# Fixed instruction orders of five engines, from one slot table to a table for each engine and batch

## What was changed

The three slot tables go. Each of the five engines gets a table for each of the eight batches with a place of every stage (9600 places to a batch), and emits its stages sorted by batch times 9600 plus place. Batches 3 to 5 have nearly the same tables; 0, 1, 2, 6 and 7 have others. The tables were filled by a walk in which an engine takes the oldest stage that can begin. Stages that were one piece (the normalisation statistics, the division of a share) are now several. The ring gets 16 places, the peaks write their scratch output to `near_row`, the transposed masks pass through `work` instead of `score`, masks 0 to 3 are enough for the first half of batch 0's steps, and semaphores of loads and stacks are split by half. Which engine does which mask additions is as before. Cut to its core:

```diff
-RING = 12
+RING = 16
-JOBS = {
-    "turn_x0": -49, "turn_x1": -39, "query0": -29, "key0": -26, ...
-AT = {
-    "load_x": [-79], "moments_x": [-62, -57], "rstd_x": [-63, -57], "shift_x": [-57, -52], "apply_x": [-55, -51],
...
+PLACES = 9600
+TENSOR = ({}, {
...
+    3: {
...
+        "turn_x": [-8107, -5269],
+        "query": [-5145, 3165],
+        "turn_context": [10046, 13982],
+        "turn_hidden": [13671, 18683],
+        "near_row": [22515, 23708],
+        "share": [25857, 26322, 27498, 27651, 30150, 30288, 30583, 30815],
...
+    7: {
...
+        "turn_context": [9902, 13328],
+        "turn_hidden": [12907, 15904],
+        "near_row": [17765, 17897],
+        "share": [19204, 19386, 19830, 20012, 20556, 20738, 21005, 21187],
...
+VECTOR = ({}, {
+    0: {
+        "probs": [0, 300, 600, 900, 1200, 1500, 1800, 2100, 2400, ...
+        "stats_x": [-3053, -2928],
+        "edges": [-2126, -1894, -1665, -1423, -985, -751, -532, -306],
...
+    7: {
...
+        "peaks": [16404, 16573, 16722, 16892, 17046, 17201, 17349, 17537],
+        "leaky": [17947, 18017, 18086, 18288, 18421, 18558, 18692, 18829, 18971, ...
...
+HIDE_HERE = {6: (1, 3, 5, 7, 9, 11, 13, 15), 7: (1, 3, 5, 7, 9, 11, 13, 15)}
+def in_order(engine):
+    found = [(b * PLACES + place, name, k, b) for b in range(BATCHES)
+             for name, places in table_of(engine, b).items() for k, place in enumerate(places)
+             if name != "hide" or here(engine, b, k)]
+    return [item[1:] for item in sorted(found, key=lambda item: item[0])]
+TURNS = [item for item in in_order("tensor") if item[0] in IN_WORK and not (item[0] == "share" and item[1] % PAIR)]
...
-            for i, n in slots():
-                at(i, n)
+            for name, k, b in in_order("vector"):
+                if name == "probs":
...
+                        if b == 0 and step % CHUNKS == 0:
+                            dve.wait_ge(masks_made, TILES * (step // CHUNKS + 1))
...
-                if n == RING:
-                    dve.wait_ge(work_done[bank_of("share1", g)], count_of("share1", g))
+                    if j == 0:
...
+                        if b:
+                            used = ("share", half * TILES + TILES - 1, b - 1)
+                            dve.wait_ge(work_done[bank_of(*used)], count_of(*used))
...
-                    out=ring[:, SCRATCH:SCRATCH + 2, :].rearrange("p a n -> p (a n)"), in0=to_row[:, :], in1=see[:, t, :],
+                        out=near_row[:, :], in0=to_row[:, :], in1=see[:, k, :], scale=1.0, scalar=-3e38, op0=ALU.add,
...
+                if name == "load_x":
...
+                    sp.wait_ge(work_done[bank_of("turn_x", k, b - 1)], count_of("turn_x", k, b - 1))
+                    sp.wait_ge(h_stored[k], b * 16)
+                    sp.dma_start(x_in[:, k], half_of(x_half, b, k)).then_inc(x_loaded[k], 16)
```

More of the change, by code:

```diff
@@ new lines @@
+GPSIMD = ({}, {
+    0: {
+        "gather": [6315, 6315, 6639, 7228, 7732, 8352, 8930, 9538, 9538, 10824, 11378, 11946, 12476, 12974, 13433,
+            14283],
+        "rstd_x": [-2834, -2680],
+        "residual": [1474, 14712],
+        "beta": [1005, 14879],
+        "rstd_y": [11668, 16224],
+        "gamma": [12143, 16794],
+        "x1": [12299, 17205],
+        "rstd_z": [12779, 17723],
+        "hide": [23486, 24076, 24242, 24419, 24567, 24727, 24940, 25504, 25560, 25610, 25714, 26110, 26201, 26818,
+            27409, 27520],
+        "add_x1": [26992, 27628, 30911, 31515],
+        "add_below": [27362, 27907, 31182, 31590],
+        "diagonal": [-156],
+    },
+    1: {
+        "gather": [6241, 6241, 6908, 7502, 7880, 8420, 9032, 9775, 9775, 10898, 11093, 11930, 12318, 13668, 13940,
+            14223],
+        "rstd_x": [-8848, -8448],
+        "residual": [9955, 14001],
+        "beta": [9537, 14061],
+        "rstd_y": [11227, 16191],
+        "gamma": [11721, 16715],
+        "x1": [11829, 17130],
+        "rstd_z": [13133, 17541],
+        "hide": [23252, 23514, 23663, 24287, 24416, 24566, 24872, 25443, 25839, 26195, 26359, 26918, 27571, 27768,
+            27958, 28080],
+        "add_x1": [27473, 28417, 30766, 31515],
+        "add_below": [27724, 28533, 30905, 31850],
+    },
+    2: {
+        "gather": [6549, 6549, 7287, 7705, 8752, 9015, 9672, 10196, 10196, 10812, 11385, 11853, 12488, 12888, 13506,
+            13760],
+        "rstd_x": [-15063, -13887],
+        "residual": [9935, 14226],
+        "beta": [9495, 14371],
+        "rstd_y": [11227, 15614],
+        "gamma": [11760, 16056],
+        "x1": [12039, 16356],
+        "rstd_z": [13092, 17149],
+        "hide": [23252, 23514, 23663, 24287, 24416, 24566, 24872, 25443, 25839, 26195, 26359, 26918, 27571, 27768,
+            27958, 28080],
+        "add_x1": [27473, 28417, 30766, 31515],
+        "add_below": [27724, 28533, 30905, 31850],
+    },
+    3: {
+        "gather": [6875, 6875, 7361, 8092, 8455, 8649, 9005, 9631, 9631, 10812, 11326, 11866, 12488, 12888, 13506,
+            13760],
+        "rstd_x": [-12148, -11490],
+        "residual": [10069, 14226],
+        "beta": [9890, 14371],
+        "rstd_y": [11201, 15614],
+        "gamma": [11760, 16056],
+        "x1": [12018, 16356],
+        "rstd_z": [13092, 17149],
+        "hide": [23252, 23514, 23663, 24287, 24416, 24566, 24872, 25443, 25839, 26195, 26359, 26918, 27571, 27768,
+            27958, 28080],
+        "add_x1": [27473, 28417, 30766, 31515],
+        "add_below": [27724, 28533, 30905, 31850],
+    },
+    4: {
+        "gather": [6875, 6875, 7361, 8092, 8455, 8649, 9005, 9631, 9631, 10812, 11326, 11866, 12488, 12888, 13506,
+            13760],
+        "rstd_x": [-10296, -9145],
+        "residual": [10069, 14226],
+        "beta": [9890, 14371],
+        "rstd_y": [11201, 15614],
+        "gamma": [11760, 16056],
+        "x1": [12018, 16356],
+        "rstd_z": [13092, 17149],
+        "hide": [23252, 23514, 23663, 24287, 24416, 24566, 24872, 25443, 25839, 26195, 26359, 26918, 27571, 27768,
+            27958, 28080],
+        "add_x1": [27473, 28417, 30912, 31464],
+        "add_below": [27724, 28538, 31203, 31664],
+    },
+    5: {
+        "gather": [6875, 6875, 7361, 8092, 8455, 8649, 9005, 9631, 9631, 10812, 11326, 11866, 12488, 12888, 13506,
+            13760],
+        "rstd_x": [-9224, -9020],
+        "residual": [10069, 14226],
+        "beta": [9890, 14371],
+        "rstd_y": [11201, 15614],
+        "gamma": [11760, 16056],
+        "x1": [12018, 16356],
+        "rstd_z": [13092, 17149],
+        "hide": [23486, 24076, 24242, 24377, 24473, 24578, 24759, 25623, 25765, 26381, 26748, 27275, 27634, 27773,
+            27979, 28924],
+        "add_x1": [27580, 28506, 30676, 31340],
+        "add_below": [27716, 28702, 30907, 31418],
+    },
+    6: {
+        "gather": [6875, 6875, 7361, 8092, 8455, 8649, 9005, 9579, 9579, 10812, 11385, 11864, 12320, 13668, 13940,
+            14223],
+        "rstd_x": [-9224, -9020],
+        "residual": [9946, 14001],
+        "beta": [9801, 14061],
+        "rstd_y": [11227, 15881],
+        "gamma": [11764, 16459],
+        "x1": [12052, 16896],
+        "rstd_z": [13133, 17418],
+        "hide": [22207, 22207, 22510, 22510, 23259, 23259, 23401, 23401, 23611, 23611, 24031, 24031, 24303, 24303,
+            24856, 24856],
+        "add_x1": [24766, 25291, 25892, 26816],
+        "add_below": [24984, 25369, 25970, 26944],
+    },
+    7: {
+        "gather": [6191, 6191, 6707, 7400, 8277, 8655, 8994, 9596, 9596, 10409, 10802, 11345, 11963, 12306, 12754,
+            13165],
+        "rstd_x": [-9224, -9020],
+        "residual": [9373, 13515],
+        "beta": [9853, 13359],
+        "rstd_y": [10931, 14231],
+        "gamma": [11579, 14856],
+        "x1": [11823, 15017],
+        "rstd_z": [12434, 15469],
+        "hide": [18033, 18033, 18235, 18235, 18505, 18505, 18776, 18776, 19057, 19057, 19327, 19327, 19598, 19598,
+            19996, 19996],
+        "add_x1": [20127, 20403, 21086, 21535],
+        "add_below": [20216, 20482, 21164, 21614],
+    },
+})
@@ new lines @@
+SYNC = ({}, {
+    0: {
+        "load_x": [0, 0],
+        "store_h": [-2067, -2005],
+        "stack_query": [-1649, 1239],
+        "stack_key": [-1211, -14],
+        "load_residual": [-834, 14160],
+        "store_x1": [12542, 17319],
+        "load_x1": [13311, 13380, 27169, 27757],
+        "store_out": [27417, 27959, 31249, 31665],
+    },
+    1: {
+        "load_x": [-10562, -10498],
+        "store_h": [-7889, -7623],
+        "stack_query": [-5345, 3247],
+        "stack_key": [-3097, -646],
+        "load_residual": [8975, 13802],
+        "store_x1": [11938, 17226],
+        "load_x1": [21368, 21990, 27583, 29039],
+        "store_out": [27774, 28913, 30970, 31915],
+    },
+    2: {
+        "load_x": [-16900, -16746],
+        "store_h": [-13478, -12131],
+        "stack_query": [-3720, 3637],
+        "stack_key": [-2890, -379],
+        "load_residual": [8960, 13717],
+        "store_x1": [12213, 16485],
```

(210 more changed lines are left out.)

1452 lines of the change are left out of this document (939 added, 513 removed), and 14 rows, old and new, of tables (JOBS, READ_AFTER).

## The program it belongs to

```python
h = relu(layernorm(x))
# layer 0, 4 heads of 32
q, k, v = h @ Wq.T + bq, h @ Wk.T + bk, h @ Wv.T + bv
scores = clip(einsum('bhnd,bhjcd->bhnjc', q, k_in_chunks) / sqrt(32), -10, 10)
scores = where(adj_in_chunks == 0, -10, scores)
attn = softmax(scores, axis=-1)                 # within each chunk of 128
out = einsum('bhnjc,bhjcd->bhnd', attn, v_in_chunks) @ Wo.T + bo + h
x = x + layernorm(out) * gamma + beta
# layer 1
h = relu(layernorm(x))
Wh = h @ W
e = leaky_relu((Wh @ a1)[:, :, None] + (Wh @ a2)[:, None, :], 0.2)
e = where(adj > 0, e, -inf)
x = x + elu(softmax(e, axis=-1) @ Wh)
```

## Baseline

| | before |
|---|---|
| median of 3 runs | 904.6 us (904.54 to 905.9) |
| the profiled execution | 901.52 us |
| its span | 899.7 us |
| mean granted TensorE clock | 0.95 |
| PE busy | 750.4 us (83%) |
| DVE busy | 762.5 us (85%) |
| ACT busy | 593.6 us (66%) |
| POOL busy | 512.3 us (57%) |
| chain that ended last | DVE 41%, PE 28%, issue 13%, ACT 9%, POOL 7%, DMA 1% |

### Profiler output for the unedited kernel

The page is one execution under the profiler, slowest core; times in us unless marked ns, Lnnn a source line. Parts: engine busy times, 40 slices in busy tenths (PEclk is TensorE's granted clock), DMA queues, the critical chain, the costliest instruction groups (busy, mean ns, idle before and its releaser), DMA issues.

```text
span 899.7 us, 14629 instructions
## 1 busy us (share of the span) xinstructions
PE 750.4 (83%) x5031; PEld 429.3 (48%) x5031; DVE 762.5 (85%) x1348; ACT 593.6 (66%) x940; POOL 512.3 (57%) x478
## 2 busy tenths in 40 slices
PE   4799999988898998898899998898899887754644
PEld 2334444344454544464455545464356435644543
DVE  4877887898989988998989899998989896786783
ACT  6686787876867587767768676767865685235242
POOL 1301453463866667655866567755855487867443
PEclk9699999999999999999999999999999999766868
DMA  8413224202311223121321142121231201010101
GB/s 271 150 71 117 71 83 141 83 24 83 124 65 55 81 94 107 59 77 42 129 87 50 66 147 70 54 82 61 70 100 38 75 14 34 19 53 24 38 4 35
DMA packets 58648, 68.58 MB, mean 76 GB/s; under 512 B 5328, under 2 KB 35024, under 8 KB 58576
## 3 DMA queue, kind: packets, MB, share of 16 engines
q1 hardware_dynamic: 57568, 67.39, 22.3%
q10 hardware_dynamic: 1008, 0.26, 0.1%
HBM read 21.50 MB, written 12.58 MB: 38 GB/s over the span
## 4 chain that ended last, share of the span: by engine, by line
DVE 41%; PE 28%; issue 13%; ACT 9%; POOL 7%; DMA 1%; DVEq 0%; POOLq 0%; SPq 0%; ACTq 0%
DVE probs L854 14%; PE work L993 10%; DVE ring L756 6%; DVE ring L782 5%; PE ctx_ps L1035 4%; PE score L1022 4%; PE sum_ps L1041 4%; PE work L915 3%; DVE small L717 3%; DVE scaled L748 3%; ACT score L649 2%; POOL ring L464 2%; DVE small L722 1%; POOL h L494 1%; DVE inverse L832 1%
## 5 line engine op out<-in xcount | busy, mean ns | idle before, releaser
L854 DVE SCALAR_TENSOR_TENSOR probs<-score,cap 128x1024 f32<-128x1024 f32 x256 | 307.8, 1211 | 27.6 <-ACT score L649 27.4
L649 ACT ACTIVATE score<-score 128x1024 f32<-128x1024 f32 x256 | 257.5, 1011 | 61.5 <-PE score L1022 60.0
L514 POOL TENSOR_TENSOR gathered<-gathered,scaled 128x512 f32<-128x512 f32 x112 | 150.0, 1339 | 147.4 <-DVE scaled L748 147.4
L1022 PE MATMUL score<-query_stack,key_stack 128*128 128x512 f32 x512 | 190.6, 455 | 41.3 <-DVE probs L854 39.9
L464 POOL TENSOR_TENSOR ring<-ring,see_t 128x512 f32<-128x512 f32 x112 | 138.2, 1243 | 50.7 <-DVE ring L782 50.7
L993 PE MATMUL work<-wh,ring 128*128 128x129 f32 x1024 | 131.6, 288 | 40.0 <-ACT ring L572 38.4
L993 PEld LDWEIGHTS work<-wh,ring 128*128 128x128 f32 x1024 | 127.6, 204 | 48.8 <-issue 45.0
L1035 PE MATMUL ctx_ps<-probs,value 128*32 128x512 f32 x1024 | 137.7, 610 | 0.7 <-ACT context L657 0.7
L1041 PE MATMUL sum_ps<-probs,one_of 128*32 128x512 f32 x1024 | 135.1, 600 | 0.0
L782 DVE SCALAR_TENSOR_TENSOR ring<-near_row,wh,to_row 128x512 f32<-128x512 f32 x128 | 107.2, 853 | 27.3 <-ACT to_row L629 20.9
L1022 PEld LDWEIGHTS score<-query_stack,key_stack 128*128 128x128 f32 x512 | 79.5, 192 | 94.5 <-DVE probs L854 77.6
(11 more groups left out here) (99 smaller groups left out, 894.6 us busy)
## 6 DMA issues: line engine op xcount, KB each, us to landing
query_stack<-query_parts SPq DMA_DIRECT2D x64, 256.0 KB, 2.5
key_stack<-key_parts SPq DMA_DIRECT2D x64, 256.0 KB, 2.6
x_in<-in_x SPq DMA_DIRECT2D x16, 256.0 KB, 3.5
h_kept<-x_in SPq DMA_DIRECT2D x16, 256.0 KB, 2.0
res<-h_kept SPq DMA_DIRECT2D x16, 256.0 KB, 2.7
h<-in_x SPq DMA_DIRECT2D x16, 256.0 KB, 3.2
x_kept<-res SPq DMA_DIRECT2D x16, 256.0 KB, 2.6
gat_x<-x_kept SPq DMA_DIRECT2D x32, 128.0 KB, 2.3
```

Of the source, the lines that this page charges most:

```text
L514: nc.gpsimd.tensor_tensor(gathered[:, :, :], gathered[:, :, :], scaled[:, :, :], ALU.add).then_inc(gathered_step, 1)
L649: nc.scalar.activation(some, some, ACT.Exp, scale=DH ** -0.5).then_inc(exp_done, 1)
L854: nc.vector.scalar_tensor_tensor(out=probs[:, step[2] % 2, h:h + GROUP, :], in0=score[:, h:h + GROUP, :], scalar=LOW, in1=caps.broadcast_t ...
L1022: last = nc.tensor.matmul(score[:, head, :], key_stack[:, head, sc * P:(sc + 1) * P], query_stack[:, head, sq * HALF:(sq + 1) * HALF], sta ...
```

## Forecast, written ahead of the run

It took DVE to bound the long middle, PE close behind, and a chain through three batches the end: 904.6 less 11 (middle) less 8 (end) is 885.6, say 886 us, 8 times in 10 between 864 and 906 us.

## Timing with the edit

The edit saved 3.7% of the run time.

The changed kernel takes 871.49 us, the median of 4 runs (870.64 to 872.15), against 904.57 us of the kernel before beside it (904.03 to 905.9): ratio 0.9632, 95% interval 0.9615 to 0.9648. The profiled execution took 870.85 us, with a span of 869.1 us.

A forecast was written before the change was run, and what follows sets the result against it.

The forecast's parts named there:

- In the middle DVE is the limit, PE close behind, and only idle time can go: Long middle: DVE 92.47 and PE 90.31 us busy in 100 us; about 500 us hold some 38 us of DVE idle time.
- The change takes no work from either engine: Whole kernel: tiles, their engines and the split of mask additions stay, so DVE and PE keep their work.
- 11 us from the middle: About 500 us of middle: half of 22 us of DVE waits for row copies and shares comes back.
- The start stays as it is: Start of the kernel: left as it is, with no gain or loss in the sum.
- 8 us from the end, by own tables for the last two batches: 147 us after the last context product: earlier residual load and shares beside the next batch's normalisation save 8 us.
- the wait for the residual's load: End: a 5.05 us wait on the chain, which own tables for batches 6 and 7 can cut by starting the load earlier.
- the free tile 12: Middle: with finer places and later loads drawn forward, it helps get back half of the 22 us, 11 us.
- The last products stay at 9.02 us: Very end: the last products keep their 9.02 us at the low clock.
- The strongest way to the other side: Fixed orders meet other durations: two more idle points on DVE in 500 us, tail unchanged, 915 us; slower by over 0.2%: 0.21.

## Afterwards

### Why the time fell, and what the prediction had right and wrong

The kernel went from 904.57 to 871.49 us (ratio 0.9632). The main cause is the new order of the stages together with the room that it uses in the ring: in the total, neither kept any of the gain without the other. (In what follows the end is the stretch behind the last attention step; a leaky tile is one of the 16 score tiles that DVE writes in the ring for each batch, and the shares are the products over them, four for each half of the tiles.) With the old order put into the changed program, ring of 16 and all, it took 907.35 us (1.0055). With the new order and a ring of 12, where tile 12 waits for the first half's shares and tiles 12 to 15 stand behind them, it took 907.67 us (1.0045). With exactly those later places, but the ring of 16 and no wait, the kernel took 897.67 us (0.9938): most of the gain was lost by the places alone, the rest by the wait.

This doesn't make the order worthless in 12 places. In that run a steady batch in the middle still fell from 99.1 to 96.5 us (94.7 in the changed kernel) and the end from 150.4 to 146.2 us; what took it back is that batches 0 to 2 grew from 226.6 to 235.9 us and batch 3 from 99.1 to 100.6 us. These tables were laid for 16 places and only moved, so the run shows what this order loses, and not what an order laid for 12 could keep.

In a steady batch of the middle the trace names what went. DVE's idle time in it fell from 7.5 to 2.5 us, and 3.8 us of these 5.0 are three waits (total us, times, longest us; first the kernel before, then the kernel after, where the division's wait alone is left):

```profile
DVE ring L782 <- ACT to_row L629: 2.4, 1, 2.4
DVE gat_inverse L794 <- PE work L993: 1.4, 1, 1.4
DVE ring L782 <- PE work L993: 0.8, 1, 0.8
```

```profile
DVE gat_inverse L1513 <- PE work L1674: 0.8, 1, 0.8
```

The first is the leaky tiles' wait for a row copy, the second the division's for the shares, the third tile 12's for the shares.

The prediction named 886 us (864 to 906); the direction and the range held, but only 19 us of the 33.1 us were forecast. Step by step:

- *In the middle DVE is the limit, PE close behind, and only idle time can go.* Right: in a steady batch DVE was busy for 91.57 us of 99.10 and is for 92.17 of 94.70.
- *The change takes no work from either engine.* True of the instructions, not of the durations: DVE's busy time rose from 762.5 to 780.8 us. The 128 leaky tiles went from 853 to 1138 ns on average.
- *11 us from the middle: half of what DVE waits for the row copies and, with the divisions, for the shares.* The kind was right, and half was too little. These two waits, 16.4 us between 220 and 588 us, fell to 2.5 us. Batches 3 to 7 up to the last attention step, about the 500 us that the prediction spoke of, take 14.6 us less: 17.9 us won in batches 3 to 6 (99.1 to some 94.7 us each) and 3.3 us lost in batch 7.
- *The start stays as it is.* It lost 4.1 us: the first `probs` tile comes 0.9 us later and batches 0 to 2 take 3.2 us longer, with 16 leaky tiles in them where there were 11. That the whole stretch up to the last attention step gave 10.5 us, so near to 11, is luck: one miss covers the other.
- *8 us from the end, by own tables for the last two batches.* This is the term that was mis-sized: the end fell from 150.4 to 130.3 us, by 20.1. What the prediction credited it with is there: the wait for the residual's load (6.7 us on GpSimd, and 5.4 us on DVE behind it) is gone, and DVE's wait for the shares before its divisions fell from 19.9 to 13.9 us. With batch 3's late stages given to batches 4 to 7 as well, so that the last two have no late stages of their own, the end took 8.7 us more, close to the 8 us, though the batches before it had changed too. What was left out is where the ring's places count. The prediction named the free tile 12 for the middle only, where its direct wait is 3.4 us in the 368 us from 220 to 588, the smallest of the three. In the end the new order leans on it far more: when in the last two batches alone tiles 12 to 15 stood behind the first half's shares and waited for them, the end grew by 16.5 us to 146.8 us, and the kernel took 887.64 us (0.9849). PE then waited 41.0 us for exponentials in place of 26.3, and DVE 23.6 us before its divisions in place of 13.9. Under the old order the same four places gave nothing there (an end of 150.2 us). The changed kernel also starts its end with 64 products fewer; but so did the run with the end of 146.8 us, 3.6 us under the kernel before, so that alone is worth little. How the 20.1 us divide between the ring and the own tables was not taken apart further, and the two overlap.
- *The last products stay at 9.02 us.* They took 7.40 us. The mean granted clock while they ran was 0.81 before (a mix of its levels, 1.2 and 2.4 GHz) and 1.00 after. This isn't what shortened the end as a whole: its shares took 308 ns a product in the changed kernel and 309 ns in the kernel before.
- *The strongest way to the other side, an order that meets other durations than it was laid for.* It didn't happen to the changed kernel, though its leaky tiles did run longer than before. How much a few places weigh is shown by the run that moved four of 16 tiles back by 0.9 to 5.1 us (14 us in batch 0), with their mask additions and exponentials: it cost about 28 us, more than the 10 us named for this way.

With the new order DVE's leaky tiles run more often beside GpSimd. The 20 leaky tiles of the kernel after with a GpSimd instruction beside them for under a tenth of their time averaged 740 ns, the 55 with one beside them for over nine tenths averaged 1357 ns; in the kernel before they were 49 tiles at 734 ns and 32 at 1097 ns (worked out from the instruction times). DVE's `scaled` tile of the first layer has one of its inputs in PSUM and takes 683 and 684 ns in the two cases. The leaky tile reads `near_row` and `to_row`, both in SBUF. The SBUF page of the Trainium skill ("SBUF — State Buffer", section "Who interferes with whom") says that a DVE instruction with two SBUF inputs contends with a GpSimd instruction that reads SBUF; the trace agrees, with 1357 against 740 ns. In the timeline of the kernel after, DVE and then GpSimd (start us, us):

```profile
310.70 1.62 DVE L1502 SCALAR_TENSOR_TENSOR ring<-near_row,wh,to_row 128x512 f32<-128x512 f32 x1
312.24 1.21 DVE L1403 SCALAR_TENSOR_TENSOR probs<-score,cap 128x1024 f32<-128x1024 f32 x1
313.37 1.75 DVE L1502 SCALAR_TENSOR_TENSOR ring<-near_row,wh,to_row 128x512 f32<-128x512 f32 x1
```

```profile
310.61 2.73 POOL L1211 TENSOR_TENSOR ring<-ring,see_t 128x512 f32<-128x512 f32 x2
313.30 1.27 POOL L1182 TENSOR_TENSOR res<-res,rows 128x512 f32<-128x512 f32 x1
```

The two leaky tiles, which each begin just behind a GpSimd addition, take 1.62 and 1.75 us, while `probs`, with its scores in PSUM, keeps its 1.21 us between them. With GpSimd's additions cut to 16 of 512 columns the leaky tiles averaged 789 ns, DVE was busy for 69.9 us less, and the kernel took 843.47 us (0.9337). GpSimd's own work is shorter in it too, so the difference to 871.49 us is not the price of the hold-up alone. And the hold-up costs little where DVE is fullest: in a steady batch DVE had 8.3 us less to do and the batch became 1.3 us shorter, with PE busy for 88.36 of 93.40 us; the end became 11.5 us shorter.

Left open: which of the many places that moved removed the waits of a steady batch, and how much an order laid anew for a ring of 12 could have kept. Neither was tried. The 4.4 us hang on more than one batch's table: with batch 3's late stages given to batches 4 to 7 as well, the kernel took 886.98 us (0.9815) and batches 4 to 6 took 96.6 to 98.4 us in place of some 94.7.

### What to carry to other kernels

More buffers can be worth nothing under the old order, and a finer order can lose its gain with the old buffers; try a ring and the order that uses it together, undo each by itself before crediting either, and look at each stretch and not only at the total. A short direct wait in the full middle can go with a long one in the end, where little lies beside it, so price a buffer's wait in both stretches. When an order fills an engine's gaps, look at the mean duration of its instructions again: part of the idle time may come back as slower instructions beside a neighbour. Whether that costs time depends on the stretch: here little in the middle, where PE was nearly as full.

### What the runs showed of the hardware

The hold-up between DVE and GpSimd was larger than the gaps in the trace had let me expect: 740 against 1357 ns for the same 128x512 tile. Between the kernels before and after the 128 tiles became longer by 36.5 us in all (285 ns each). In batches 3 to 6 DVE's time in them rose by 11.3 us, from 55.5 to 66.8 us, and these batches became 17.9 us shorter even so. How far an order is from robust was also new to me: the same instructions on the same engines took 871.49 or 897.67 us by the place of a few tiles (0.9632 and 0.9938 of the kernel before on the same chip).
